# Routing both feed-forward layers through one-expert tiles in three phases of tokens

## The chip, the cores and the metric

One core of a Trainium2 chip runs the whole program in one launch. The metric is the device time of that launch in microseconds. Three runs of the kernel before gave 777.83, 778.22 and 781.39 us; the median is 778.22.

## The reference, cut to what matters

A wavelet step turns eight images into rows, 32 text rows are added to each, and 8 x 288 = 2304 tokens of width 256 result. Four blocks follow, each added to its input after a layer norm: an attention per position over the images, a mixture of experts, a grouped-query attention, and a second mixture of experts. The two mixtures are what changes:

```python
# layer 0: of 2 groups of 4 experts the better one, then 2 of its 4 experts
scores = sigmoid(x @ router_weight.T)          # 2304 x 8
comb   = one_hot(top2) * score / sum           # a weight of its own for each token
y      = (silu(x @ w_gate[e]) * (x @ w_up[e])) @ w_down[e]     # inner width 128
out    = sum_e comb[:, e] * y[e] + shared(x)   # one shared expert of width 128
# layer 1: the 2 best of 8; the weight is the mean over all tokens of that expert
wmean[e] = sum(topw of e) / count(e)
out      = sum_e where(chosen, wmean[e] * y[e]) + shared(x)    # shared width 256
```

All products are in float32 quality: each operand is split into a high part (float32r) and a remainder, and three products are summed.

## The kernel before, in words

The tokens lie in 18 tiles of 128 (NT), in 6 groups of 3 (NG, GT); `h` holds them all in SBUF. Every engine runs its own program in order, and semaphores join them. `split3` (L1630 to L1636) issues the three products. Positions are spread over partitions, so the projection of an image for the second attention needs all 18 tiles.

Layer 0's mixture is dense. `experts(0)` runs 54 units: 6 of the shared expert and, for each group, 8 routed ones. A unit is 12 matmuls of 384 columns for gate and up (weights stationary) and, two units later, 9 products of 256 columns for down. ACT applies silu and rounds the gated product to its high part, VectorE multiplies (L1435), takes the remainder (L1440) and adds the result with the token's weight `cmb` to `h` (L1455), which is zero for experts not chosen. The routing (`choose_groups`, `compare`, `count`, `chosen`, `weigh`) is laid between the first six units. The statistics of finished groups are taken under the units of the next (`tile_stats`), so `before_last` normalises the first rows of the next stage before the last result is in.

Layer 1's mixture is routed already. `shared_experts` (12 units of half an expert, L1340 on VectorE, L1817 on PE) hides the routing: `sides` splits each token's two experts into a lower and a higher one, `running` and `places` (L1304) give every token a slot in each of two sides of 24 one-expert tiles, `tile_table` says which expert a tile has. GpSimd scatters the normalised rows with their token numbers to DRAM (`slots`, L641, 36 indirect DMAs of 128 rows). SP writes `h` with the shared result to the output (L517) and loads pairs of tiles (`xg`, L528). `chosen_experts` (L1856) runs the 24 pairs: transposes of the rows, gate and up, silu, transpose of the gated product, down. In each iteration PE first reads the next pair's two expert numbers into registers, then issues gate/up of pair i, the middle transposes of i-1, down of i-2 and the row transposes of i+2. ACT and VectorE take turns in weighting the results with the tile's mean weight into a ring `yb` (L804, L1413), and GpSimd adds them to the output in DRAM by token number (L651, 48 accumulating indirect DMAs).

The order on each queue is written by hand. On VectorE an instruction that waits holds everything behind it; `own.settle()` waits for its own earlier results. `keep_warm` and `warm_up` are products whose result nobody uses, which keep PE busy.

## Time and profile before

| | |
|---|---|
| median of three runs | 778.22 us |
| the profiled execution: time, span | 781.39, 779.6 us |
| its mean granted clock of PE | 0.954 |
| busy: PE, VectorE, ACT, POOL | 688.0, 513.2, 327.9, 242.1 us |
| DMA | 60.81 MB, mean 78 GB/s |

The stages in the trace: start and first attention to 121 us, layer 0's rows and logits to 146, its experts to 320, normalised rows to 337, second attention to 588, layer 1's rows to 609, its shared experts to 662, its pairs to 748, the rest of the writes to 779.6.

How it is read: busy time is the time in which an engine works on an instruction; PEld is the loading of weights beside PE. A timeline row is start, duration, engine, line of the kernel, operation, output<-input and shape, and in brackets the idle time before it and what ended it. `x3` is a count. The granted clock is a share of 2.4 GHz, so 0.50 is 1.2 GHz.

### The profile page before, as it was taken

To read this page: it belongs to the slowest core of one execution; us is meant where nothing else is said; L and a number is where in the kernel's file an instruction comes from. 1 tells how busy PE (TensorE), PEld (TensorE's weight loads), DVE (VectorE), ACT (ScalarE), POOL (GpSimd) and SP (SyncE) were. 2 spreads that over 40 slices of the span, in tenths; PEclk is the share of its full clock that TensorE was granted. 3 is DMA by queue.
4 is the path that set the end of the run, shared out by engine and by line. 5 is a ranking of instruction groups with operands and counts; after the bars stand their busy time and mean duration, and the time that the engine had idled before them with its cause. 6 is when DMAs were issued, how large, how long until landed. Compare 5 with 4: busy or idle time off the path is not lost.

```text
span 779.6 us, 13456 instructions
## 1 busy us (share of the span) xinstructions
PE 688.0 (88%) x4604; PEld 535.0 (69%) x4604; DVE 513.2 (66%) x1114; ACT 327.9 (42%) x599; POOL 242.1 (31%) x207
## 2 busy tenths in 40 slices
PE   5889996999999999999999999999998877888930
PEld 4569993799999999875544444434475777788830
DVE  7976767597777777847666666646778575455520
ACT  1234453533333333323677677656543322344420
POOL 0125652000000000044012533212262037788785
PEclk9999995999999999999999999969999999899975
DMA  8780000000000000046455466600230025788664
GB/s 321 288 292 1 1 1 0 2 1 1 1 0 0 0 0 0 1 116 139 62 107 101 96 103 97 106 13 17 63 154 0 1 83 180 235 152 151 106 74 54
DMA packets 37372, 60.81 MB, mean 78 GB/s; under 512 B 8284, under 2 KB 31484, under 8 KB 36680
## 3 DMA queue, kind: packets, MB, share of 16 engines
q1 hardware_dynamic: 23880, 46.30, 21.9%
q0 software_dynamic: 8640, 11.16, 8.4%
q10 hardware_dynamic: 4800, 2.66, 2.0%
q8 instruction: 32, 0.52, 0.3%
q14 instruction: 20, 0.16, 0.1%
HBM read 38.96 MB, written 27.60 MB: 85 GB/s over the span
## 4 chain that ended last, share of the span: by engine, by line
PE 70%; DVE 15%; issue 5%; ACT 3%; DMA 3%; POOL 3%; POOLq 0%; SPq 0%; DVEq 0%; ACTq 0%
PE PS L1634 14%; PE PS L1636 12%; PE PS L1635 12%; PE PS L2018 8%; PE PS L1993 5%; PE PS L2002 5%; PE PS L2026 3%; POOL out_tokens L651 2%; PE PS L2109 2%; DVE MX L1542 1%; PE PS L1873 1%; DVE stats L1083 1%; PE PS L1642 1%; PE PS L1732 1%; DVE xn L1092 1%
## 5 line engine op out<-in xcount | busy, mean ns | idle before, releaser
L1542 DVE TENSOR_REDUCE MX<-PS 128x2 f32<-128x576 f32 x144 | 108.5, 755 | 62.5 <-PE PS L2002 61.5
L884 ACT ACTIVATE PR<-PS 96x768 f32<-96x768 f32 x144 | 115.9, 807 | 59.4 <-PE PS L1993 57.2
L651 POOL DMA_INDIRECT out_tokens<-yb,ids x48 | 74.3, 1548 | 17.7 <-issue 13.4
L1634 PE MATMUL PS<-xTh,W0h 128*128 (+1 forms) x216 | 73.1, 338 | 0.3 <-DVE aa L1435 0.3
L1636 PE MATMUL PS<-xTl,W0h 128*128 (+1 forms) x216 | 72.7, 337 | 0.0
L1635 PE MATMUL PS<-xTh,W0l 128*128 (+1 forms) x216 | 72.7, 337 | 0.0
L1455 DVE SCALAR_TENSOR_TENSOR h<-PS,cmb,h 128x256 f32 (+1 forms) x162 | 68.4, 478 | 5.1 <-issue 1.2
L2018 PE MATMUL PS<-PR,VA 128*32 128x288 f32 x768 | 69.0, 435 | 0.6 <-ACT yr L918 0.6
L581 POOL MEMSET neg<- 2x576 f32 x1 | 0.6, 569 | 198.6 <-DVE h L1455 198.6
L2002 PE MATMUL PS<-KS,QS 48*128 48x288 f32 x288 | 54.9, 377 | 7.3 <-DVE MX L1542 7.1
L1993 PE MATMUL PS<-QS,KS 50*96 50x384 f32 x288 | 60.8, 420 | 0.4 <-DVE MX L1542 0.4
L1993 PEld LDWEIGHTS PS<-QS,KS 50*96 50x96 f32 x288 | 23.5, 160 | 50.2 <-ACT PR L884 26.5
L823 ACT ACTIVATE sg<-PS 128x384 f32<-128x384 f32 x54 | 26.4, 489 | 67.3 <-PE PS L1636 67.2
L1435 DVE TENSOR_TENSOR aa<-sg,PS 128x384 f32<-128x384 f32 x54 | 29.9, 553 | 35.8 <-ACT sg L823 35.7
L591 POOL TENSOR_TENSOR ql<-qf,qh 128x288 fp32r<-128x288 f32 x24 | 19.0, 798 | 110.3 <-ACT qh L855 110.2
L641 POOL DMA_INDIRECT slots<-xaug,posI x36 | 35.9, 997 | 55.5 <-issue 54.9
L827 ACT ACTIVATE ah<-aa 128x384 fp32r<-128x384 f32 x54 | 28.4, 526 | 46.4 <-DVE aa L1435 46.4
L2002 PEld LDWEIGHTS PS<-KS,QS 48*128 48x128 f32 x288 | 28.2, 191 | 27.1 <-DVE MX L1542 13.4
L1634 PE MATMUL PS<-W0h,ah 128*128 128x256 f32 x162 | 45.6, 281 | 0.9 <-DVE al L1440 0.9
L1636 PE MATMUL PS<-W0l,ah 128*128 128x256 f32 x162 | 45.8, 283 | 0.0
L1635 PE MATMUL PS<-W0h,al 128*128 128x256 f32 x162 | 45.6, 282 | 0.0
L1634 PEld LDWEIGHTS PS<-xTh,W0h 128*128 128x128 f32 x216 | 40.5, 188 | 0.6 <-DVE aa L1435 0.5
(319 smaller groups left out, 1757.1 us busy)
## 6 DMA issues: line engine op xcount, KB each, us to landing
slots<-in_pads SPq DMA_DIRECT2D x2, 3168.0 KB, 17.7
xg<-slots SPq DMA_DIRECT2D x24, 264.0 KB, 3.4
QS<-scrH SPq DMA_DIRECT2D x28, 144.0 KB, 4.5
W1raw<-in_w SPq DMA_DIRECT2D x2, 1920.0 KB, 9.3
W0raw<-in_w SPq DMA_DIRECT2D x1, 3456.0 KB, 11.4
scrH<-qh SPq DMA_DIRECT2D x8, 432.0 KB, 2.5
scrL<-ql SPq DMA_DIRECT2D x8, 432.0 KB, 2.7
wD<-in_wD SPq DMA_DIRECT2D x1, 2304.0 KB, 11.7
```

The costliest lines, as they stand in the source:

```text
L641: pool.indirect_dma_start(slots[:, :], row_at(ap=posI[:, c, j:j + 1], axis=0), xaug[:, j, :], None, bounds_check=NTILE * P - 1, oob_is_err ...
L651: pool.indirect_dma_start(out[:, :], row_at(ap=ids[:, q, a:a + 1], axis=0), yb[:, q % NYR, a, :], None, bounds_check=TOK + SLOT * P - 1, o ...
L884: A_(PR[0:KT, ca:cb + 1:cb - ca, :], PS[0:KT, b:b + 2, 0:CW], ACT.Exp).then_inc(s["e_exp"], 1)
L1435: V.tensor_tensor(aa[:, b], sg[:, b], PS[:, 2 + b, 0:GW], ALU.mult).then_inc(s["u_mul"], 1)
L1455: ins = V.scalar_tensor_tensor(out=hj, in0=PS[:, b + t // 2, (t % 2) * D:(t % 2) * D + D], scalar=cmb[:, ds(g * GT + t, 1), e:e + 1].squee ...
L1542: V.tensor_reduce(MX[:, hf, z:z + NSH // 2 + 1:NSH // 2], PS[:, b:b + 2, 0:POS], AX_X, ALU.max).then_inc(s["e_mx"], 1)
L1634: M(out_, wh, xh, start=(start and c == 0), stop=False)
L1635: M(out_, wl, xh, start=False, stop=False)
L1636: ins = M(out_, wh, xl, start=False, stop=(stop and c == n - 1))
L1993: ins = M(PS[0:KT, 2 * (U % 2) + a, 0:CW], KS[i % NQB][r, g * POS + kt * KT:g * POS + kt * KT + KT], QS[i % NQB][r, g * HQ + cc * CW:g * H ...
L2002: ins = M(PS[:, bank + a, 0:POS], QS[i % NQB][r, c * P:c * P + P], KS[i % NQB][r, g * POS:g * POS + POS], start=True, stop=True, tile_posi ...
L2018: ins = M(PS[32 * hh:32 * hh + 32, 6, 0:POS], VA[i % 2][:, kt, Y_G[n], :], PR[:, c0:c0 + 3, :].rearrange("p c w -> p (c w)")[:, hh * POS:h ...
```

## The change

Both mixtures now run the same routed code, `shared_experts(L)` and `chosen_experts(L)`; the dense `experts` is gone. The tokens are routed in three phases of 6, 9 and 3 tiles (PHG = 2, 3, 1 groups). In a phase of n tiles both choices of a token share one order of slots: 2n + 7 one-expert tiles hold every split over 8 experts, so 19 + 25 + 13 = 57 tiles, run as 29 pairs (58 tiles) in each layer, whatever the data. Results are stored by SP in slot order in a DRAM tensor `results`; GpSimd gathers the two rows of each token (36 gathers a layer, in a ring of 6 tiles), and VectorE adds them to `h` with the token's two weights (`combine`). `COMBINE` says in which iteration of the pair loop a tile is combined: ten of the 18 within the loop, eight behind it. The output is written from `h` at the end. Layer 0's statistics follow each combination, and its last rows are normalised group by group. The logits come in token order from PE (`logits`, the router's weights moving), so that ACT's copies and the transposes back go. `slots` and `results` are filled once at the start (4 DMAs of 3.7 MB instead of 2 of 3.2 MB).

Cut to its core:

```diff
-NSHARED = {0: NG, 1: 2 * NG}
+HALVES = (1, 2)
+PHG = (2, 3, 1)
+NPH = len(PHG)
+J0 = [GT * sum(PHG[:n]) for n in range(NPH)]
+NJ = [GT * n for n in PHG]
+PTL = [2 * n + NE - 1 for n in NJ]
+T0 = [sum(PTL[:n]) for n in range(NPH)]
+PARTS = ((0,), (1, 2))
+NPAIR = (sum(PTL) + 1) // 2
+NXG = 4
+NYR = 4
+NGB = 6
+AHEAD = 7
+RANK_N = (3, 4)
+COMBINE = [15, 16, 17, 18, 19, 20, 27, 28, 29, 30] + [NPAIR + 2] * 8
...
 SP
+        def chosen_experts(L):
+            def pair_in(q):
+                for n in range(phase_of(2 * q), phase_of(2 * q + 1) + 1):
+                    if n not in landed:
+                        sp.wait_ge(s[f"r_s{n}"], 16 * 2 * NJ[n] * (L + 1))
+                        landed.append(n)
+                if q >= NXG:
+                    sp.wait_ge(s["r_T"], L * NPAIR + q - NXG + 1)
+                sp.dma_start(xg[L][:, q % NXG, :, :], slots[...])
+            def pair_out(q):
+                sp.wait_ge(s[f"r_ye{q % 2}"], uses(L, 2, q % 2) + q // 2 + 1)
+                sp.dma_start(results[...], yb[L][:, q % NYR, :, :]).then_inc(s[f"d_y{q % NYR}"], 16)
+            for q in range(AHEAD):
+                pair_in(q)
+            for q in range(NPAIR):
+                pair_out(q)
+                if q + AHEAD < NPAIR:
+                    pair_in(q + AHEAD)
...
 POOL
+        def chosen_experts(L):
+            for n in range(NPH):
+                pool.wait_ge(s["n_xn"], STAGE[FFN[L]] + sum(PHG[:n + 1]))
+                pool.wait_ge(s["f_pos"], NPH * L + n + 1)
+                for j in range(J0[n], J0[n] + NJ[n]):
+                    for c in range(2):
+                        pool.indirect_dma_start(slots[:, :], row_at(ap=posI[:, c, j:j + 1], axis=0), xaug[:, j, :], None, ...)
+            for n in range(NPH):
+                last_pair = (T0[n] + PTL[n] - 1) // 2
+                for b in range(NYR):
+                    pool.wait_ge(s[f"d_y{b}"], 16 * (uses(L, NYR, b) + (last_pair - b) // NYR + 1))
+                for j in range(J0[n], J0[n] + NJ[n]):
+                    wait(pool, s["r_cmb"], NT * L + j - NGB + 1)
+                    for c in range(2):
+                        pool.indirect_dma_start(gb[L][:, j % NGB, c, :], None, results[:, :], row_at(ap=posI[:, c, j:j + 1], axis=0), ...)
-                pool.indirect_dma_start(out[:, :], row_at(ap=ids[:, q, a:a + 1], axis=0), yb[:, q % NYR, a, :], None,
-                                        bounds_check=TOK + SLOT * P - 1, oob_is_err=True, compute_op=ALU.add)
...
 VectorE, between the units of the shared experts
+                if n == 0:
+                    places(0, early)          # ahead of the first gated product
+                if n == RANK_N[L]:
+                    own(V.tensor_copy(ranks[:, :, :], PS[:, 2 + n % 2, ...]))
+                if n == 0:
+                    tile_table(0)
+                    choose(L, 1)
+                if n == 1:
+                    compare(L, 1, 0, NE // 2)
+                if n == 2:
+                    compare(L, 1, NE // 2, NE)
+                    select(1)
+                if n == RANK_N[L]:
+                    for ph, a in zip(PARTS[1], after):
+                        places(ph, ranks[:, a:a + NJ[ph] + 1, :])
+                        tile_table(ph)
+                if n == RANK_N[L] + 1:
+                    shares((1e-20, 1e-8)[L])
...
+        def combine(L, j):
+            dve.wait_ge(s[f"d_g{j % NGB}"], 32 * (L * (NT // NGB) + j // NGB + 1))
+            own(V.scalar_tensor_tensor(out=h[:, j, :], in0=gb[L][:, j % NGB, 0, :], scalar=wgt[:, 0, j:j + 1], in1=h[:, j, :], op0=ALU.mult, op1=ALU.add))
+            own.settle()
+            V.scalar_tensor_tensor(out=h[:, j, :], in0=gb[L][:, j % NGB, 1, :], scalar=wgt[:, 1, j:j + 1], in1=h[:, j, :], ...).then_inc(s["r_cmb"], 1)
+        def combine_stats(j):
+            combine(0, j)
+            dve.wait_ge(s["r_cmb"], j + 1)
+            own(bn(j, h[:, j, :]))
...
+        moments(0, CUT)
+        invert(0, CUT)
+        images_rows(0)
+        images_rows(1)
+        for g in range(PHG[0], NG):
+            for j in range(g * GT, g * GT + GT):
+                if COMBINE[j] >= NPAIR + 2:
+                    combine_stats(j)
+            own.settle()
+            moments(g * GT, GT)
+            low("e", g - 2, g % 2 * 2)
+            invert(g * GT, GT)
+            images_rows(g)
...
 PE
+        def rank(part, R):
+            for ph in PARTS[part]:
+                a, n = J0[ph] + ph, NJ[ph]
+                M(R[ph], lt[:, :], sel[:, a:a + n + 1, :], start=True, stop=False)
+                for j in range(n):
+                    M(R[ph][:, j + 1:n + 1, :], ones[:, :], sel[:, a + j:a + j + 1, :].broadcast_to([P, n - j, NE]), ...)
+            for n in range(nf * NG):
+                gate_up(n)       # n == 0: waits for f_sel, f_raw and issues rank(0); n == RANK_N[L]: rank(1)
+                if n >= LAG and (n - LAG) % nf == nf - 1:
+                    down((n - LAG) // nf)
```

## Rows read from the trace of the kernel before

**Rows 1.** page: the chain that ended last, by line

```profile
PE PS L1634 14%; PE PS L1636 12%; PE PS L1635 12%; PE PS L2018 8%; PE PS L1993 5%; PE PS L2002 5%; PE PS L2026 3%; POOL out_tokens L651 2%; PE PS L2109 2%; DVE MX L1542 1%; PE PS L1873 1%; DVE stats L1083 1%; PE PS L1642 1%; PE PS L1732 1%; DVE xn L1092 1%
```

**Rows 2.** windows: us, busy (count) PE, PEld, DVE, ACT, POOL, clock, DMA share, GB/s

```profile
146.00:170.00 24.00, 23.74 (x152) 23.19 (x152) 18.40 (x59) 8.20 (x17) 0.00 (x0) 1.00 0.00 1
...
170.00:318.00 148.00, 147.84 (x982) 147.63 (x980) 113.00 (x253) 48.66 (x96) 0.00 (x0) 1.00 0.00 0
...
318.00:337.00 19.00, 16.80 (x103) 14.66 (x103) 17.32 (x51) 5.99 (x9) 0.82 (x2) 1.00 0.01 1
...
609.00:662.00 53.00, 43.65 (x261) 41.02 (x261) 32.66 (x85) 13.70 (x27) 21.15 (x21) 0.94 0.26 93
...
669.00:748.00 79.00, 71.60 (x555) 65.75 (x556) 43.73 (x114) 36.80 (x91) 62.50 (x45) 1.00 0.76 142
...
748.00:779.60 31.60, 0.37 (x4) 0.16 (x2) 0.88 (x2) 0.84 (x2) 21.18 (x14) 0.56 0.53 62
```

**Rows 3.** timeline, PE, pairs: start us, busy us, engine, line, operation

```profile
662.39 2.02 PE L1873 MATMUL PS<-ident,xg 128*128 128x128 f32 x8 [0.65 <-DMA xg<-slots]
...
672.24 0.60 PE L1873 MATMUL PS<-ident,xg 128*128 128x128 f32 x4
...
740.08 0.60 PE L1873 MATMUL PS<-ident,xg 128*128 128x128 f32 x4
...
748.09 0.28 PE L1636 MATMUL PS<-W1l,ahr 128*128 x1
```

**Rows 4.** POOL's indirect DMAs: ns least/median/most, first and last start

```profile
L641 POOL DMA_INDIRECT slots<-xaug,posI x36: 978/982/1199, 634.5 to 680.1; - x36
...
L651 POOL DMA_INDIRECT out_tokens<-yb,ids x48: 1544/1548/1585, 681.4 to 771.6; - x48
```

**Rows 5.** page's DMA issues: out<-in, queue, count, KB, us to landing

```profile
slots<-in_pads SPq DMA_DIRECT2D x2, 3168.0 KB, 17.7
...
xg<-slots SPq DMA_DIRECT2D x24, 264.0 KB, 3.4
...
scrH<-qh SPq DMA_DIRECT2D x8, 432.0 KB, 2.5
...
slots<-xaug,posI POOLq DMA_INDIRECT x36, 2.8
...
out_tokens<-yb,ids POOLq DMA_INDIRECT x48, 3.8
```

**Rows 6.** timeline of DVE: first and last of 10 chained placing steps

```profile
630.08 0.42 DVE L1308 TENSOR_TENSOR more<-PS,srt 128x252 f32<-128x252 f32 x1 [1.00 <-PE PS L1636]
...
633.35 0.18 DVE L1327 TENSOR_SCALAR posI<-pos 128x36 int32<-128x36 f32 x1
```

**Rows 7.** timeline of DVE: a unit of the dense stage, with the idle before

```profile
155.10 0.56 DVE L1440 TENSOR_TENSOR al<-aa,ah 128x384 fp32r<-128x384 f32 x1 [0.59 <-ACT ah L827]
```

**Rows 8.** tile h: weighted additions and statistics, ns least/median/most

```profile
L1455 DVE SCALAR_TENSOR_TENSOR h<-PS,cmb,h x162: 472/476/487, 157.1 to 324.1; 128x256 f32 x120, 128x256 f32<-128x256 f32 x42
...
L1083 DVE BATCH_NORM_STATS2 stats<-h x72: 404/410/428, 40.2 to 590.0; 128x6 f32<-128x256 f32 x45, - x27
```

**Rows 9.** timeline of DVE: idle before the gated product of a pair

```profile
694.93 0.42 DVE L1401 TENSOR_TENSOR ar<-sgr,PS 128x256 f32<-128x256 f32 x1 [1.08 <-ACT sgr L789]
```

**Rows 10.** timelines, PE and DVE, layer 0's FFN to next projection

```profile
319.77 0.28 PE L1636 MATMUL PS<-W0l,ah 128*128 128x256 f32 x1
...
337.32 0.37 PE L1634 MATMUL PS<-xTh,a1h 128*128 128x288 f32 x1 [0.37 <-issue]
...
325.74 0.17 DVE L960 TENSOR_TENSOR mt<-stats 128x3 f32<-128x3 f32 x1
...
327.50 1.05 DVE L1092 TENSOR_SCALAR xn<-h,mv,rstd 128x256 f32<-128x256 f32 x3
```

**Rows 11.** windows around a PE idle of layer 1, columns as in rows 2

```profile
632.00:635.00 3.00, 0.14 (x1) 0.00 (x0) 2.90 (x7) 0.90 (x2) 0.45 (x1) 1.00 0.00 0
...
635.00:638.00 3.00, 2.62 (x13) 2.62 (x14) 2.31 (x7) 0.52 (x1) 2.39 (x3) 0.60 0.61 221
```

More of the change, by code:

```diff
@@ new lines, in build @@
+    sel = seq("sel", [P, NT + NPH, NE], cur=ak)
+    ranks = seq("ranks", [P, NT - CUT + len(PARTS[1]), NE], cur=ak)
+    more = seq("more", [P, NE, KTMAX], cur=ak)
+    ntile = seq("ntile", [P, NE], cur=ak)
+    below = seq("below", [P, NE, NE], cur=ak)
+    first = seq("first", [P, NPH, NE], cur=ak)
+    rbase = seq("rbase", [P, NE], cur=ak)
+    qmx = seq("qmx", [P, NT], cur=ak)
+    qsm = seq("qsm", [P, NT], cur=ak)
+    posI = seq("posI", [P, 2, NT], I32, cur=ak)
+    passed = seq("passed", [P, max(PTL), NE - 1], cur=ak)
@@ L375, in build @@
         sem(f"u_{n}")
-    for n in ("lg", "lgT", "lgt", "sig"):
-        sem(f"f_{n}")
     assert len(S) < 157, len(S)
@@ L388, in img, with phase_of, uses @@
         return t.rearrange("p (j c) -> p j c", j=NT)[:, :, ds(i * RG, RG)]
+    def phase_of(tile):
+        return max(n for n in range(NPH) if tile >= T0[n])
+    def uses(L, ring, n):
+        return L * ((NPAIR - n + ring - 1) // ring)
     def stack_in(eng, i, a):
@@ L936, in _ @@
         std(0, NT)
-        for g in range(NG + 1):
-            if g < NG:
-                high("p", g, 2 * (g % 3))
-            if g:
-                logits(1, g - 1, (g - 1) % 2, 6)
-            if g == 3:
-                A_(unit[:, :], unit[:, :], ACT.Sigmoid)
-        sigmoid(1, 7)
-        shared_experts()
-        chosen_experts()
+        prep(1, lambda g: 2 * (g % 3))
+        shared_experts(1)
+        chosen_experts(1)
     @block.vector
@@ new lines, in shared_experts @@
+            after = [J0[ph] - CUT + ph - 1 for ph in PARTS[1]]
+            for n in range(nf * NG):
+                if n == 0:
+                    dve.wait_ge(s["u_gu"], UB[L] + 1)
+                    places(0, early)
+                if n == RANK_N[L]:
+                    dve.wait_ge(s["u_gu"], UB[L] + n + 1)
+                    own(V.tensor_copy(ranks[:, :, :], PS[:, 2 + n % 2, GW:GW + (NT - CUT + len(PARTS[1])) * NE].rearrange("p (j e) -> p j e", e=NE)))
+                if L == 1 and n == SUM_N:
+                    dve.wait_ge(s["u_gu"], UB[L] + n + 1)
@@ new lines, in logits, with prep @@
+            ins.then_inc(s["f_lg"], 1)
+        def prep(L, bank):
+            c = FFN[L]
+            for g in range(NG + 1):
+                if g < NG:
+                    if g > 1:
+                        pe.wait_ge(s["n_lo"], STAGE[c] + g - 1)
+                    transpose_group(c, g, xaug[:, g * GT:g * GT + GT, :], bank(g))
+                if g:
+                    logits(L, g - 1)
+        def rank(part, R):
+            for ph in PARTS[part]:
+                a, n = J0[ph] + ph, NJ[ph]
+                r = R[ph]
+                M(r, lt[:, :], sel[:, a:a + n + 1, :], start=True, stop=False)
+                for j in range(n):
+                    M(r[:, j + 1:n + 1, :], ones[:, :], sel[:, a + j:a + j + 1, :].broadcast_to([P, n - j, NE]), start=False, stop=(j == n - 1))
```

892 lines of the change are left out of this document (352 added, 540 removed).

## The prediction

> **What bounds the kernel now.** I read the page's chain first: the three lines of the split product on TensorE (L1634 to L1636) are 38% of the span, and GpSimd's accumulating write L651 stands in it with 2% [rows 1]. So the time is TensorE's, stage by stage, except at the end. The windows by stage show where [rows 2]. Layer 0's dense FFN (54 units of one expert by three token tiles) keeps PE busy 23.74 of 24.00 and 147.84 of 148.00 us: it is TensorE's own pace, 172 us for 54 units, 3.19 us each. Layer 1's shared experts take 53 us with PE busy 43.65; there the routing on VectorE holds PE up. The 24 pairs of layer 1 run with PE busy 71.60 of 79 us. In the last 31.6 us PE works 0.37 us and POOL 21.18: that is the queue of accumulating writes. The timeline of PE gives the pair loop its pitch: the transposes of pair 3 start at 672.24 and those of pair 23 at 740.08, 67.84/20 = 3.39 us a pair; from the first transposes (662.39) to the last down product (748.37) it is 86.0 us for 24 pairs, and PE had to wait 0.65 us for data at its head [rows 3].
>
> **The change part by part, as a sum against the profiled execution** (span 779.6, time 781.39 us; its time is 3.2 us over the median of the runs, 778.22, so the sum is brought to the median at the end).
>
> *Layer 0, dense units to pairs.* Out go the 48 routed units, 48 x 3.19 = 153 us of PE; the six shared ones stay. In come 29 pairs. By the measured loop they take 86.0 + 5 x 3.39 = 103.0 us from the first transposes to the last down product [rows 3]: the same 12 gate/up, 4 + 2 transposes and 6 down products a pair.
>
> *Layer 0, shared stage.* Before, 6 units hid the routing at PE's pace (146 to 170 [rows 2]). Now places must be known before the first pair, and VectorE's chain is the stage. The 36 scatters were issued 1.30 us apart (45.6/35) and landed in 2.8 [rows 4, 5]. Ten chained placing steps over 252 elements took 3.45 us (630.08 to 633.53) [rows 6]; the new ones are under 100 elements, and I take 2.4 each for three phases, 0.75 for each of three tile tables. The group choice is 2.0, compares 0.85 + 0.95, the selection 1.3, shares and weights 2.8, and one copy of ranks with a wait for PE 2.5: in all 19.8 us (small steps like those at the two ends of rows 6, 0.18 to 0.42 each; an estimate, with 12 and 25 as its bounds). Before the first gated product PE needs gate, rank and up, 3.7 us. A unit's own gated product, rounding on ACT and remainder are about 1.77 us of VectorE's time, of which it idles 0.59 for ACT [rows 7]; six are 10.6. The last two down products are 2.0 and PE at half clock adds 2.5 (below). From a start at 147.5, 1.3 later than now, because the first phase's group choice (2.0) stands ahead of the last low half, this gives 147.5 + 19.8 + 3.7 + 10.6 + 2.0 + 2.5 = 186 for the first pair's transposes. The first phase's 12 scatters start at about 153.6 and have landed by 172; the second phase's 18 by 198, and pair 9, which needs them, comes at 186 + 30: both are hidden, with 14 and 15 us in hand. The doubled filling of scratch (14.8 instead of 6.3 MB) lies far ahead: two of 3.2 MB landed in 17.7 us [rows 5], so it ends near 85, and the first scatter comes at 153. Nothing.
>
> *Combining inside the loop.* Ten tiles are combined within the loop, at 2 x 0.476 + 0.41 us of statistics [rows 8], 1.40 with the waits between. VectorE sits idle 1.08 us before the gated product that follows an iteration in which it evicts results too [rows 9], longer where ACT evicts, and PE needs that product only an iteration later. So I take 0.5 us; the bounds are 0 and 10 x 0.4 = 4 us. Last down product: 186 + 103.0 + 0.5 = 289.5, against 320.05 before [rows 10]: 30.5 us gained.
>
> *Layer 0's tail.* Before, 17.3 us lay between that product and the first projection (337.32) [rows 10], since statistics of 15 tiles had been taken under the dense units. Now VectorE ends the loop 2.6 us after PE (tiles 8 and 9), then moments, root and two groups of normalised rows (to 6.3); then four groups, each with moments 0.89 (325.74 to 326.63), low half 0.87 (326.63 to 327.50) and rows 0.98 + 0.2 [rows 10], and ahead of that the combining of 0, 2, 3 and 3 tiles at 1.40: 3.0 + 5.8 + 7.2 + 7.2. That is 29.5; transposes, high and low of the last group are 3.0. So 32.6 us, 15.3 more. In layer 0 the gathers are hidden behind this chain: POOL issues the last one 16.5 after the product and it lands near 18, the chain asks for it at 22. Gain left in layer 0: 30.5 - 15.3 = 15.2, and less 2.0 for the clock.
>
> *The clock.* After a stretch with PE busy 0.14 of 3 us its granted clock averaged 0.60 over the next 3 us of nearly full work [rows 11], so such a gap costs 1 to 2 us of products at 1.2 GHz. I count 2.0 for the projections after the long tail and 2.5 in layer 0's shared stage. Net of layer 0: 13.2 us. Smaller edits (logits in token order, which save ACT's copies; no token numbers beside the rows; smaller constants) change a few tenths beside PE's transposes; I count them as nothing, and 1 us if they stood bare.
>
> *Layer 1's middle.* VectorE's routing there is about as long as before (I count 16 against 18 us: three placings instead of one, but no side tables, running sums or tile weights); PE's units set the end. First transposes at 661.7. Scatters start some 20 us earlier and the base rows are no longer written at that time, so the first loads are ready: 0.65 and 0.4 us of waits go. Last product: 661.7 + 103.0 - 0.4 = 764.3, against 748.4: 15.9 us later, which is the price of five more pairs.
>
> *Layer 1's tail.* Before, 31.2 us. Now POOL sets it. Results of pair 21 release the second phase: VectorE copies them out in iteration 23, ready 3.7 us into it (one pitch and a handover), and the store lands 3.2 later (between 2.5 and 3.4 [rows 5]), so POOL starts 7.2 after that iteration's begin; the last down product comes 21.7 after it (five pitches, and 4.75 for pair 28 to pass through the two later steps). From there 24 gathers follow in POOL's order, the last six behind the others although they wait for pair 28 only. No row has a gather. Nearest are the scatter, 0.98 us and 1.30 apart, and the accumulating write, 1.55 and 1.85 (1.92 with its first) apart [rows 4]; a gather accumulates nothing, so I take 1.29; the ends are 0.98, without any gap between them, which is 7.4 less, and 1.85. 7.2 + 24 x 1.29 - 21.7 = 16.5 us after the product the last one is issued, at 18.0 landed, combined at 19.1. Then the last rows go out (432 KB landed in 2.5, so 3 with the issue [rows 5]) and the execution ends 4.2 after a landing, as now (771.6 + 3.8 [rows 4, 5] to 779.6). 26.2 us: 5.0 less than before. Layer 1: 15.9 - 5.0 = +10.9.
>
> Whether VectorE slows the gathers is open. The 36 scatters ran beside VectorE's products and took 978 to 1199 ns [rows 4], so at most 0.22 us more than their median: 24 x 0.22 would be 5 us more in layer 1. I take nothing. The Trainium skill says that GpSimd writes its own DMAs' descriptors and is locked out of them while VectorE runs in a two-port mode ("DMA: Bandwidth & Descriptors", SWDGE vs HWDGE vs iDMA); By that rule, priced by the worst scatter, the time would be 781; the medians speak for 776.
>
> *Sum.* -13.2 + 10.9 = -2.3 us: 779.1 for this execution, x 778.22/781.39 = 775.9 us at the median. Differences under 0.5% (774.3 to 782.1) can't be told from no change; the forecast lies in that band, a little on the fast side.
>
> **The rivals.** *Gathers cost what accumulating writes do* (1.85 apart). For: the same queue, and the gather's rows are as long as the written ones. Against: the plain scatter's rows are as long too, and only the accumulating write was dear. Layer 1 gains 24 x 0.56 = 13.4; in layer 0 the same 13.4 less 4 of slack, 9.4. Result 775.9 + 22.8 = 798, slower. It decides from 1.53 us apart on.
>
> *VectorE's chains are shorter than my serial sum.* For: it was busy only 32.66 of 53 us in layer 1's shared stage [rows 2], and much of what I chain may overlap. If layer 0's shared stage takes 30 instead of 38.5 us and the tail's chain 5 less, the time is 776 - 13.5 = 762.
>
> *The combining stands in the pairs' way.* VectorE executes in order, and a gather that is late holds the next gated product and so PE. For: in every other pair there is about 1.1 us of idle for 1.4 of work [rows 9]. 0.4 us on 10 iterations of both layers and 1 us on some for a late gather give 8 to 14; 776 + 11 = 787. Against: gathers have 5 us in hand.
>
> **How the numbers follow.** Forecast 0.42, own range 766 to 786 (the bounds of combining, shared stage and clock): 0.15 of it faster, 0.20 within, 0.07 slower. Dear gathers 0.17, all slower. Shorter chains 0.24, all faster. Combining in the way 0.17: 0.04 within, 0.13 slower. So faster 0.39, same 0.24, slower 0.37. The range 760 to 797 leaves out half of the dear gathers and a third of the shorter chains' side.
>
> **What would show it.** Right: layer 0's first pair transposes near 186, its last down product near 290, the first projection 32 us behind; gathers 1.3 apart; layer 1's end 26 us behind its last product; a pair pitch of 3.4 in both. Wrong: gathers over 1.5 apart, PE idle in the loop with VectorE's weighted addition as the releaser, or a tail of layer 0 that ends with a gather's landing instead of VectorE's chain.

## The result, and the profile after

The changed kernel takes 786.39 us (median of 4 executions, 781.46 to 788.63); the kernel before, on the same chip, 778.19 (777.83 to 781.39). The ratio is 1.0098, 95% interval 1.0066 to 1.013: slower by 1%. Forecast were 775.9 us and no difference to be seen. Not what was expected, then: the time lies 10.5 us above the forecast, and the loss is real.

One thing has to be known before the two traces are laid side by side: the profiled execution of the changed kernel (span 779.7 us, time 781.46) is its fastest, that of before (779.6, 781.39) its slowest. Two equal spans hide a difference of 8.2 us in the medians, so stage lengths are compared over several kernels below. In some executions of a kernel the granted clock falls further and the time is more than 1.5% above that kernel's fastest: the ratios leave these out, and the traces of the control (span 794.8) and of v3 are of such executions.

The windows of the changed kernel by stage (us, busy time and count of PE, PEld, DVE, ACT, POOL, granted clock, DMA share, GB/s) answer to [rows 2]: layer 0's shared stage, its pairs, its tail, layer 1's preparation and shared stage, its pairs, its tail.

```profile
150.20:198.00 47.80, 35.73 (x169) 34.71 (x170) 27.26 (x101) 7.39 (x14) 21.55 (x22) 0.68 0.23 79
...
198.00:298.00 100.00, 91.55 (x698) 84.62 (x697) 61.22 (x127) 43.50 (x101) 37.89 (x39) 0.97 0.61 187
...
298.00:333.00 35.00, 21.39 (x98) 19.76 (x97) 29.66 (x94) 7.67 (x13) 14.06 (x15) 0.78 0.23 69
...
582.00:657.50 75.50, 68.96 (x419) 65.02 (x418) 50.56 (x164) 19.91 (x36) 32.92 (x33) 0.89 0.20 68
...
657.50:756.00 98.50, 89.40 (x698) 82.11 (x696) 58.65 (x120) 43.28 (x101) 27.75 (x28) 1.00 0.57 176
...
756.00:779.70 23.70, 0.03 (x1) 0.00 (x0) 8.97 (x19) 0.60 (x1) 13.30 (x13) 0.54 0.58 203
```

The dense stage of 148 us with PE full is gone; 100 us of pairs and two stages with PE waiting stand in its place. The granted clock is 0.68 in layer 0's shared stage and 0.78 in its tail, where it was 1.00 before. The page's chain by line names lines that stood nowhere in the forecast's sum as terms of their own, against [rows 1]: L1758 (the ranking products) with 2%, L1737 and L1735 (the logits) with 2 and 1%: 5% by the page's rounded shares, some 39 us of the span. (Before, the logits went through the split-product lines L1634 to L1636, so the page cannot show them apart.)

```profile
PE PS L1588 10%; PE PS L1590 8%; PE PS L1589 8%; PE PS L1941 8%; PE PS L1916 5%; PE PS L1925 5%; PE PS L1837 3%; PE PS L1949 3%; PE PS L2032 2%; PE PS L1722 2%; DVE stats L1077 2%; PE PS L1758 2%; PE PS L1737 2%; DVE MX L1501 2%; PE PS L1735 1%
```

**The ranking products.** The timeline of PE in layer 0's shared stage (start, busy us, engine, line, operation, count, idle before and its releaser):

```profile
152.30 0.51 PE L1756 MATMUL PS<-sel,lt 128*128 128x56 f32 x2
...
152.60 2.69 PE L1758 MATMUL PS<-sel,ones 128*128 128x48 f32 x12
...
171.37 0.72 PE L1756 MATMUL PS<-sel,lt 128*128 128x80 f32 x2 [5.06 <-DVE sel L1233]
...
171.88 3.93 PE L1758 MATMUL PS<-sel,ones 128*128 128x72 f32 x18
...
175.66 0.61 PE L1756 MATMUL PS<-sel,lt 128*128 128x32 f32 x2
...
176.09 1.43 PE L1758 MATMUL PS<-sel,ones 128*128 128x24 f32 x6
...
177.37 0.67 PE L1588 MATMUL PS<-xTh,W0h 128*128 128x384 f32 x1
```

A float32 product leaves two records. The first ranking holds PE from 152.30 to 155.14, the second from 171.37 to 177.37: 6.0 us for 28 records of some 0.21 us, each over 24 to 80 columns only, while VectorE waits. The waits of VectorE from 147 to 199 (engine, line waited for: us in total, times, longest) show it:

```profile
DVE ranks L1346 <- PE PS L1590: 8.4, 1, 8.4
...
DVE more L1245 <- PE PS L1590: 6.7, 1, 6.7
```

**The logits and the clock.** Twelve products a group, each with a 128x128 weight load for 16 or 8 columns. The windows of this stretch, columns as above:

```profile
134.00:138.00 4.00, 4.00 (x21) 4.00 (x21) 2.15 (x5) 0.82 (x2) 0.00 (x0) 0.50 0.00 0
...
154.00:158.00 4.00, 4.00 (x16) 4.00 (x16) 0.49 (x3) 0.49 (x1) 0.00 (x0) 0.50 0.02 4
...
158.00:162.00 4.00, 4.00 (x19) 4.00 (x18) 3.02 (x13) 0.98 (x2) 1.19 (x1) 0.70 0.00 0
...
174.00:178.00 4.00, 4.00 (x19) 4.00 (x20) 0.00 (x0) 0.00 (x0) 1.94 (x2) 0.50 0.27 98
```

PE is recorded as busy for every microsecond, and the granted clock is 0.50, the 1.2 GHz level, from 134 to 160. In the timeline it rises at 160, during the wide products (384 columns) of the second unit, whose starts come 0.32 us apart before and 0.17 after. Before the change the trace has this stretch at the full clock from 138 on ([rows 2] shows it from 146).

Layer 1's preparation has the same logits. Before the change its window is at the full clock; in the changed kernel the first 39.4 us behind the last residual addition are at 0.78:

```profile
588.33:609.00 20.67, 17.31 (x102) 10.37 (x100) 15.40 (x40) 8.86 (x15) 1.34 (x1) 1.00 0.00 0
...
582.10:621.50 39.40, 37.83 (x207) 35.06 (x206) 26.21 (x93) 11.59 (x19) 7.28 (x7) 0.78 0.05 17
```

**What came as forecast.** The timeline's pair transposes of pair 0, pair 3 (layer 1) and pair 28 answer to [rows 3]:

```profile
198.04 1.27 PE L1837 MATMUL PS<-ident,xg 128*128 128x128 f32 x5
...
664.77 0.49 PE L1837 MATMUL PS<-ident,xg 128*128 128x128 f32 x3
...
747.57 0.60 PE L1837 MATMUL PS<-ident,xg 128*128 128x128 f32 x4
```

From 664.77 to 747.57 are 25 pitches of 3.31 us; forecast were 3.39. The gathers, which no row of before had shown, as a line of their tile (ns least, median, most, first and last start), and the page's lines of the store of results and of the two fillings of scratch:

```profile
L611 POOL DMA_INDIRECT gb<-results,posI x72: 1008/1015/1267, 242.9 to 772.1; - x72
```

```profile
results<-yb SPq DMA_DIRECT2D x58, 256.0 KB, 2.3
...
slots<-in_pads SPq DMA_DIRECT2D x2, 3712.0 KB, 25.2
...
results<-in_pads SPq DMA_DIRECT2D x2, 3712.0 KB, 35.4
```

1.015 us each, landed in 3.1; in POOL's timeline of layer 1's tail they start 1.32 apart:

```profile
760.25 1.01 POOL L611 DMA_INDIRECT gb<-results,posI  x1 [0.30 <-DMA results<-yb]
...
772.12 1.02 POOL L611 DMA_INDIRECT gb<-results,posI  x1 [0.30 <-issue]
```

So a gather costs what a scatter does [rows 4], the rival of dear gathers (1.85 apart) is out, and the cheap end, 0.98, too. The fillings of scratch took 25.2 and 35.4 us per 3.7 MB (the slowest landed near 84, forecast 85) and ended long before the first scatter at 160.8.

### The profile page after: what moved, and what is told of

Its sections match the earlier page's. It is cut to its first block, busy times and chain, and to the rows that moved or that the text cites. A ratio compares the mean times of both kernels' runs of the same rounds, so it can differ in the third digit from the quotient of the medians.

```text
span 779.7 us, 13864 instructions
## 1 busy us (share of the span) xinstructions
PE 669.3 (86%) x4528; PEld 523.5 (67%) x4528; DVE 509.7 (65%) x1160; ACT 323.9 (42%) x604; POOL 277.3 (36%) x268
## 4 chain that ended last, share of the span: by engine, by line
PE 65%; DVE 21%; issue 6%; DMA 3%; ACT 2%; POOL 1%; SPq 0%; POOLq 0%; DVEq 0%; ACTq 0%
PE PS L1588 10%; PE PS L1590 8%; PE PS L1589 8%; PE PS L1941 8%; PE PS L1916 5%; PE PS L1925 5%; PE PS L1837 3%; PE PS L1949 3%; PE PS L2032 2%; PE PS L1722 2%; DVE stats L1077 2%; PE PS L1758 2%; PE PS L1737 2%; DVE MX L1501 2%; PE PS L1735 1%
## 5 line engine op out<-in xcount | busy, mean ns | idle before, releaser
L611 POOL DMA_INDIRECT gb<-results,posI x72 | 73.6, 1023 | 135.0 <-DMA results<-yb 114.5
L602 POOL DMA_INDIRECT slots<-xaug,posI x72 | 71.6, 994 | 98.6 <-DVEq L1265 77.9
L1398 DVE TENSOR_TENSOR xsl<-PS,xsh 128x512 fp32r<-128x512 f32 x58 | 40.0, 691 | 29.0 <-ACT xsh L788 28.6
L788 ACT ACTIVATE xsh<-PS 128x512 fp32r<-128x512 f32 x58 | 34.4, 595 | 26.6 <-PE PS L1837 26.5
L1588 PE MATMUL PS<-W1h,xsh 128*128 x116 | 35.5, 306 | 8.8 <-issue 5.6
L1588 PE MATMUL PS<-W0h,xsh 128*128 x116 | 36.3, 313 | 7.5 <-issue 6.6
L1837 PE MATMUL PS<-ident,xg 128*128 128x128 f32 x232 | 35.7, 280 | 0.0
L1589 PE MATMUL PS<-W0h,xsl 128*128 x116 | 33.4, 288 | 0.0
L1590 PE MATMUL PS<-W0l,xsh 128*128 x116 | 33.4, 288 | 0.0
L1590 PE MATMUL PS<-W1l,xsh 128*128 x116 | 32.8, 283 | 0.0
## 6 DMA issues: line engine op xcount, KB each, us to landing
slots<-in_pads SPq DMA_DIRECT2D x2, 3712.0 KB, 25.2
results<-in_pads SPq DMA_DIRECT2D x2, 3712.0 KB, 35.4
```

The source lines that it names most:

```text
L602: pool.indirect_dma_start(slots[:, :], row_at(ap=posI[:, c, j:j + 1], axis=0), xaug[:, j, :], None, bounds_check=NTILE * P - 1, oob_is_err ...
L611: pool.indirect_dma_start(gb[L][:, j % NGB, c, :], None, results[:, :], row_at(ap=posI[:, c, j:j + 1], axis=0), bounds_check=NTILE * P - 1 ...
L1398: V.tensor_tensor(xsl[:, q % 2], PS[:, q % 2, :].rearrange("p (a k c) -> p a k c", a=2, k=KC), xsh[:, q % 2].bitcast(F32), ALU.subtract).t ...
L1588: M(out_, wh, xh, start=(start and c == 0), stop=False)
L1589: M(out_, wl, xh, start=False, stop=False)
L1590: ins = M(out_, wh, xl, start=False, stop=(stop and c == n - 1))
```

## The experiments

The changed kernel ran again, and ten variants of it. Every ratio is to the kernel before on the same chip; the medians are of all executions, on three chips, so differences are taken from the ratios. The second table takes the stages out of the profiled execution of each: when the first gate product of layer 0 starts, from there to the first pair's transposes, the pairs to the end of the last down product, the tail to the first projection of the attention; the attention to layer 1's last residual addition; layer 1 from there to its first pair, its pairs, its tail to the end.

| kernel | median us | ratio [95%] |
|---|---|---|
| changed, again (ctl) | 788.86 | 1.0106 [1.0074, 1.0138] |
| bfloat16 ranks (v1) | 772.57 | 0.9908 [0.9883, 0.9933] |
| wide filler products (v2) | 790.14 | 1.0149 [1.0127, 1.0171] |
| both (v3) | 793.31 | 1.0010 [0.9971, 1.0048] |
| logits wide, layer 0 (v8) | 776.49 | 0.9980 [0.9956, 1.0005] |
| logits wide, both layers (v14) | 770.84 | 0.9895 [0.9856, 0.9934] |
| the same and bfloat16 ranks (v11) | 757.50 | 0.9752 [0.9718, 0.9786] |
| v1 and a warm tail (v10) | 770.65 | 0.9913 [0.9886, 0.9941] |
| v1 and two phases (v5) | 764.47 | 0.9824 [0.9777, 0.9872] |
| v11 and two phases (v12) | 753.52 | 0.9689 [0.9655, 0.9724] |
| v12, additions earlier (v13) | 754.89 | 0.9705 [0.9669, 0.9741] |

| trace | first gate | shared 0 | pairs 0 | tail 0 | attention | to pair, 1 | pairs 1 | tail 1 |
|---|---|---|---|---|---|---|---|---|
| changed | 150.2 | 47.8 | 100.2 | 34.6 | 249.3 | 75.4 | 98.5 | 23.7 |
| ctl | 153.5 | 48.0 | 99.2 | 34.8 | 255.1 | 81.8 | 98.6 | 23.7 |
| v1 | 153.2 | 39.7 | 100.5 | 34.8 | 246.5 | 76.5 | 98.8 | 23.7 |
| v2 | 156.2 | 47.6 | 99.1 | 34.9 | 246.4 | 80.2 | 98.5 | 23.7 |
| v3 | 155.9 | 38.9 | 100.5 | 34.9 | 261.0 | 78.1 | 98.5 | 23.6 |
| v8 | 145.3 | 45.3 | 100.0 | 34.0 | 246.1 | 80.4 | 98.6 | 23.8 |
| v14 | 144.9 | 48.8 | 100.2 | 34.8 | 246.6 | 70.0 | 98.4 | 25.2 |
| v11 | 147.5 | 38.4 | 99.2 | 33.5 | 246.5 | 67.5 | 98.3 | 24.2 |
| v10 | 153.7 | 39.9 | 100.5 | 33.2 | 247.1 | 71.5 | 98.5 | 23.7 |
| v5 | 151.0 | 43.7 | 86.4 | 39.1 | 254.2 | 72.5 | 85.3 | 33.4 |
| v12 | 150.0 | 42.9 | 86.6 | 39.1 | 246.4 | 66.7 | 85.2 | 35.0 |
| v13 | 148.2 | 44.2 | 86.6 | 39.2 | 247.5 | 68.3 | 86.6 | 33.4 |

**Control.**

> The changed kernel once more, unchanged: the control for the runs beside it. Its profiled execution had a span of 779.7 us, its others 784.5 to 786.8. Theory: the loss of about 1% against the kernel before stands, ratio 1.005 to 1.014, and a second trace shows the same two stretches of half clock in layer 0 (134 to 160 and 168 to 181). Rival: the loss is scatter between executions; then the ratio's interval takes in 1.000.

The loss stands, and layer 0's two stretches of half clock are there (134 to 162, 172 to 184). What differs between two traces of the same code is the granted clock: the windows of the control from 360 to 390 (attention) and 590.6 to 630 (layer 1's preparation):

```profile
360.00:390.00 30.00, 29.55 (x138) 16.32 (x142) 15.79 (x25) 13.43 (x21) 1.59 (x2) 0.62 0.39 72
...
590.60:630.00 39.40, 37.78 (x172) 34.73 (x171) 22.14 (x74) 9.66 (x15) 3.08 (x3) 0.65 0.01 4
```

At 0.62 and 0.65 of the clock with PE as busy as ever: 5.8 us in the attention and 6.4 in layer 1 over the other trace. The pairs and the tails agree within 1.0 us. The two are not alike: the attention is at 0.62 in few traces, but layer 1's preparation took 80.2 and 80.4 us in v2 and v8 too, which have the same code there. The changed kernel's own profiled execution, with 75.4, was the lucky one.

**bfloat16 ranks.**

> Ranking products only: their three operands (0/1 selection, triangle, ones) are bfloat16, exact for these values, so each of the 21 products a layer is one pass with one weight load instead of two. In the trace of the changed kernel the 14 products of the second ranking occupy PE from 171.4 to 177.4 while VectorE waits 8.35 us for them, the 7 of the first 2.9 us while VectorE waits 6.4 (layer 1) for them. Theory A (these products, 42 records of 0.2 us each a layer, are the mis-sized term): the passes halve or better, so 1 to 2 us less before the first placing and 3 to 4.5 before the second in layer 0, some 3 in layer 1; first pair transposes of layer 0 near 192.5 instead of 198.0; total 6 to 10 us less than the control (ratio to before about 1.000). Rival B (only the granted clock counts; at half clock the shared unit's wide products take their place): 0 to 2.5 us less.

```diff
-    sel = seq("sel", [P, NT + NPH, NE], cur=ak)
+    sel = seq("sel", [P, NT + NPH, NE], BF16, cur=ak)
+    lt_b = seq("lt_b", [P, P], BF16, cur=ak)
+    ones_b = seq("ones_b", [P, P], BF16, cur=ak)
-                M(r, lt[:, :], sel[:, a:a + n + 1, :], start=True, stop=False)
+                M(r, lt_b[:, :], sel[:, a:a + n + 1, :], start=True, stop=False)
-                    M(r[:, j + 1:n + 1, :], ones[:, :], sel[:, a + j:a + j + 1, :]...
+                    M(r[:, j + 1:n + 1, :], ones_b[:, :], sel[:, a + j:a + j + 1, :]...
```

2.0% less than the control by the ratios, some 15 us: more than the 6 to 10 of theory A, and the rival B (0 to 2.5) is out. The first pair comes at 192.9, where theory A put it (192.5). PE's timeline of the second ranking, same columns:

```profile
171.77 0.25 PE L1761 MATMUL PS<-sel,lt_b 128*128 128x80 bf16 x1 [5.06 <-DVE sel L1238]
...
171.82 0.52 PE L1763 MATMUL PS<-sel,ones_b 128*128 128x72 bf16 x9
...
172.20 0.19 PE L1761 MATMUL PS<-sel,lt_b 128*128 128x32 bf16 x1
...
172.23 0.22 PE L1763 MATMUL PS<-sel,ones_b 128*128 128x24 bf16 x3
```

From the start of these 14 products to the next gate product it is now 0.54 us (171.77 to 172.31) instead of 6.0, and VectorE's waits from 150 to 194 (placing, then the copy of the ranks) fall from 6.7 and 8.4 us:

```profile
DVE more L1250 <- PE PS L1595: 4.1, 1, 4.1
...
DVE ranks L1351 <- PE PS L1595: 2.9, 1, 2.9
```

The direct part is 8 us in layer 0's shared stage: 39.7 against 47.8, 48.0 and 47.6 in the three traces with float32 ranks and the same logits (changed, ctl, v2). In layer 1 it is some 4: 76.5 against 80.2 and 80.4 in v2 and v8, though the changed kernel's own trace had 75.4. The attention gives nothing to count: 246.5 is what v2 and v8 have too, and the control's 255.1 belongs to its execution. That leaves some 3 us that these traces do not place.

The Trainium skill says ("TensorE: Matmul & The Clock Gate", section Weight-path perf modes — Fast Weight Load (FWL) and DoubleRow) that a load of 128 weights is sped up, about twofold by measurement, where its type is not fp32. The weight loads of the second ranking, in the changed kernel and here, both at a granted clock of 0.50, differ by more than that:

```profile
171.75 3.96 PEld L1758 LDWEIGHTS PS<-sel,ones 128*128 128x128 f32 x18
...
171.78 0.47 PEld L1763 LDWEIGHTS PS<-sel,ones_b 128*128 128x128 bf16 x9
```

0.22 us a load against 0.05. The direction agrees, but the type and the number of passes changed together, so no run here shows that rule by itself.

**Wide products added.**

> Three added 384-column products of data already there, results unused, behind the logits of each group from the second on, in layer 0's preparation only (15 products, 0.16 us each at full and 0.32 at half clock: 2.4 to 4.8 us more work). Theory C (the half clock from 134 to 160 follows from PE being occupied by products of 16 and 8 columns, whose time is weight loading): the granted clock is 1.00 from about 142 on, the logits take 1.5 instead of 2.6 us a group, the first placing comes at 152 to 155 instead of 157.4, the first pair of layer 0 at 193 to 196; total 1 to 5 us less than the control. Rival B: the clock does not rise for them; then the added work costs 3 to 5 us and the placing comes at 160 or later.

```diff
                 if g:
                     logits(L, g - 1)
+                if L == 0 and g > 1:
+                    for _ in range(3):
+                        M(PS[:, 0, 0:GW], xTh[:, 0, 0:P], xTh[:, 0, 0:GW], start=True, stop=True)
```

The clock did not rise. Windows of this kernel, columns as above:

```profile
134.00:138.00 4.00, 4.00 (x20) 4.00 (x19) 2.81 (x7) 0.81 (x1) 0.00 (x0) 0.50 0.02 4
...
146.00:150.00 4.00, 4.00 (x19) 3.90 (x18) 1.93 (x12) 0.60 (x1) 0.00 (x0) 0.50 0.00 0
```

0.50 from 134 to 162; the first scatter comes at 166.6 (control 164.0), and the kernel is 0.4% slower than the control. Theory C in this form is refuted: some wide products between the small ones do not bring the clock back, and their time is simply added.

**Both.**

> Both edits together: bfloat16 ranking products and the 15 wide products. Theory (two separate causes, additive): first pair of layer 0 at 188 to 191, near the 186 that was predicted; total 8 to 13 us less than the control, ratio to before 0.993 to 0.999. Rival: they overlap (at full clock the ranking products are cheap enough): no more than the better one of the two alone gives.

The two do not add up: the first pair is at 194.8 (expected 188 to 191), and the ratio 1.001 is 1.0% below the control's, half of what bfloat16 ranks give alone. Ten of the 13 executions took 790 us or more, hence the median of 793.3; in v1 and v2, which have one of the two edits each, none lay that far from the rest. The shared stage is short as in the bfloat16 kernel (38.9), but the attention of the profiled execution took 261.0 us. It is less than the better one alone gives, as the rival allowed; the 15 products cost time and bring nothing back. Why this pair of edits so often meets the low clock in the attention is not shown.

**The logits in the old form, layer 0.**

> The logits of layer 0 alone back in the form of the kernel before: the 16 router columns are the stationary operand, three token tiles (384 columns) the moving one, 4 products a group instead of 12 of 16 or 8 columns with a 128x128 weight load each; then a copy on ScalarE and three transposes back. Ranking stays fp32. Theory C (the small products keep PE occupied at half clock, 2.6 us a group): PE's part per group falls to some 1.3 us, the granted clock rises some 15 us sooner than 160, the second ranking runs as before; first gated product to first pair about 47 us less 1 to 3, from the last attention product to the first pair 4 to 8 us less; total 3 to 8 us less than the control's 788.9, ratio to before 1.001 to 1.009. Rival: transposes and normalisation set this stage (VectorE 3.93 of 4 us busy at its head), the logits are hidden: within 2 us of the control.

```diff
-                for k in range(KC):
-                    M(all_, xTh[:, k, z], rwx[L][:, k, :], start=(k == 0), stop=False)
-                for k in range(KC):
-                    ins = M(high, xTl[:, k, z], rwx[L][:, k, 0:NE], start=False, stop=(k == KC - 1))
+            for k in range(KC):
+                M(PS[0:2 * NE, 1, 0:GW], rwx[L][:, k, :], xTh[:, k, z], start=(k == 0), stop=False)
+            for k in range(KC):
+                ins = M(PS[0:NE, 1, 0:GW], rwx[L][:, k, 0:NE], xTl[:, k, z], start=False, stop=(k == KC - 1))
...
+            A_(lgT[:, g % 2], PS[0:2 * NE, 1, 0:GW], ACT.Copy).then_inc(s["f_lgT"], 1)
...
+                ins = nc.tensor.transpose(PS[:, 7 - part, a:a + 2 * NE], lgT[:, g % 2, t * P:t * P + P], ident[0:2 * NE, 0:2 * NE])
```

1.3% less than the control, some 10 us and more than the 3 to 8 expected. Most of it lies ahead of the first gate product (145.3 against 150.2 and 153.5), 2.5 to 2.7 in the shared stage. (The form is that of the kernel before, not its count: that one ran six products a group with 8 router columns each.) Windows of this kernel, columns as above:

```profile
134.00:138.00 4.00, 4.00 (x23) 2.33 (x22) 2.64 (x7) 2.28 (x4) 0.00 (x0) 0.72 0.02 4
...
138.00:142.00 4.00, 3.31 (x23) 1.99 (x23) 3.62 (x12) 3.68 (x7) 0.00 (x0) 1.00 0.00 0
```

PE gets the same logits in fewer busy microseconds, and the clock is 1.00 from 138 on. A group's logits in its timeline, two records each for the high and the low half and three for the way back, took some 1.2 us:

```profile
138.87 0.52 PE L1757 MATMUL PS<-xTh,rwx 128*16 128x384 f32 x2
...
139.23 0.51 PE L1759 MATMUL PS<-xTl,rwx 128*8 128x384 f32 x2
...
139.67 0.35 PE L1768 MATMUL PS<-ident,lgT 16*128 16x16 f32 x3
```

In the changed kernel the four records of one tile fill 0.86 us (137.60 to 138.46), three times that a group:

```profile
137.60 0.57 PE L1735 MATMUL PS<-rwx,xTh 128*128 128x16 f32 x2
...
138.03 0.57 PE L1737 MATMUL PS<-rwx,xTl 128*128 128x8 f32 x2
```

So in this stretch the form matters, and three wide products added behind twelve small ones do not help: with the router stationary the work shrinks to what PE can do in its gaps, and the clock comes back; with the tokens stationary PE and its weight loads are busy all the time (4.00 of 4 us each, against 3.31 and 1.99). Whether the clock is lifted by the width of the products or by the gaps' going to other work, these runs do not tell apart.

**The four corners.**

> The fourth corner of the two edits: wide logits in both layers, ranking products left fp32. So far: neither 788.9, bfloat16 ranks 772.6, both 757.5. If the two causes are independent: 788.9 - (772.6 - 757.5) = 773.8 (771 to 777). If they overlap (with the clock up, the fp32 ranking costs less, since its 42 records a layer are shorter at full clock): below 771.

> bfloat16 ranking and the wide logits in both layers (layer 1's transposes then rotate over two pairs of banks instead of three). If both causes are real and additive: bfloat16 alone gave 772.6, so 763 to 769 (ratio 0.980 to 0.988). Rival: the logits were hidden in layer 0 and in layer 1 the third pair of banks mattered: 772 to 776.

Neither edit 1.0106, logits 0.9895, ranks 0.9908, both 0.9752. Alone the logits give 2.1% and the ranks 2.0%; together 3.5%, some 28 us. The missing 0.6% would be an overlap (in v14 VectorE waits 4.8 instead of 6.7 us for the first float32 ranking), but the four intervals together leave it open by 0.7% either way, so it is not shown. The expectation of 763 to 769 for both was too careful by 6 us.

Both layers count. Between v8 and v14 only layer 1's logits differ: the ratio falls by 0.8%, and the way to layer 1's first pair from 80.4 to 70.0 us. The windows behind the last residual addition, v8 and then v14:

```profile
570.70:610.10 39.40, 37.83 (x173) 34.95 (x172) 22.26 (x74) 9.89 (x16) 3.40 (x3) 0.65 0.01 4
...
575.30:610.00 34.70, 30.17 (x178) 22.27 (x176) 26.83 (x96) 14.00 (x25) 7.81 (x7) 1.00 0.05 19
```

In the control the same stretch was at 0.65 too, in the changed kernel at 0.78. Over all traces the way to layer 1's first pair is 71.5 to 81.8 us with the narrow logits and 66.7 to 70.0 with the wide ones; the clock behind the last residual addition is 0.65 to 0.87 with the narrow, 1.00 (v14, v11), 0.95 (v12) and 0.85 (v13) with the wide. So the low clock there comes mostly with the narrow form. With both edits (v11) VectorE's waits for the rankings in layer 0, ranks and placing, are down to:

```profile
DVE ranks L1361 <- PE PS L1605: 2.9, 1, 2.9
...
DVE more L1260 <- PE PS L1605: 1.1, 1, 1.1
```

**A warm tail.**

> bfloat16 ranking, and 56 more filler products of 384 columns in layer 0's tail, where PE waits 2.6, 5.4 and 4.1 us for VectorE's normalised rows (WARM_E from 22, 5, 5, 5, 9 to 22, 16, 32, 25, 9); all fit into those waits at full clock. Theory D (the idle tail is what sends the projections, and in some executions the first 10 to 40 us of the attention, to half clock; attention stage 246 to 261 us from run to run): first projections at full clock, 1.5 to 3 us less, and the spread of the times shrinks; median 768 to 771 against 772.6 for bfloat16 alone. Rival: the clock in the attention falls for another reason; then within 1 us, or up to 2 slower because fillers delay the transposes.

```diff
-WARM_E = [22, 5, 5, 5, 9]
+WARM_E = [22, 16, 32, 25, 9]
```

Half of theory D holds. The windows of the first projections, v1 and then this kernel:

```profile
327.00:331.00 4.00, 4.00 (x23) 4.00 (x22) 1.37 (x3) 0.45 (x1) 0.23 (x1) 0.71 0.00 0
...
327.00:331.00 4.00, 3.66 (x27) 3.69 (x28) 1.91 (x5) 1.27 (x3) 1.48 (x2) 1.00 0.02 4
```

With PE kept busy in the tail the projections run at full clock, and the tail takes 33.2 instead of 34.8 us, as expected. In the time that does not show: ratio 0.9913 against 0.9908. The other half fails: one execution in eight still took 782.6, so what throws the clock down in some attentions is not this gap alone.

**Two phases.**

> bfloat16 ranking and two phases of 12 and 6 token tiles instead of three of 6, 9 and 3: 31 + 19 = 50 one-expert tiles, 25 pairs instead of 29 a layer. By the measured pitch of 3.35 us the four pairs give back 13.4 us in each layer. Against it: the first 24 scatters (31.7 us at 1.32) must have landed before the first pair (layer 0: 161 + 32 + 2.4 = 195 against 193), all of the first phase's logits must be there before its ranking (2 to 4 us later), and in layer 1 the 12 gathers of the last phase start only after the last result has been stored: tail 30 to 33 us instead of 23.9. Sum: -13.4 + 5 in layer 0, -13.4 + 3 + 8 in layer 1: 756 to 766. Rival (tails and scatters eat what the pairs give): 770 or more.

```diff
-PHG = (2, 3, 1)
+PHG = (4, 2)
-PARTS = ((0,), (1, 2))
+PARTS = ((0,), (1,))
-COMBINE = [15, 16, 17, 18, 19, 20, 27, 28, 29, 30] + [NPAIR + 2] * 8
+COMBINE = [21, 22, 23, 24, 25, 25, 26] + [NPAIR + 2] * 11
```

0.8% less than with bfloat16 ranks alone, inside what was expected. In the traces the pairs give back 14.1 and 13.5 us, the tails take 4.3 and 9.7, layer 0's shared stage 4.0.

> bfloat16 ranks, wide logits in both layers, and two phases (12 and 6 token tiles, 25 pairs instead of 29). With bfloat16 alone two phases gave 8.1 us (772.6 to 764.5), out of 26.8 that eight pairs of 3.35 us are worth: layer 0's tail was 39.8 instead of 35.6 us, layer 1's 33.7 instead of 23.9. The same here: 757.5 - 8 = 749 (747 to 752). Rival: the wide logits bring the last group of the first phase later (copy and transposes back stand behind them), so its ranking, the 24 scatters and the first pair come later: 752 to 757.

753.5: the rival's 752 to 757, not 749. On top of the wide logits two phases are worth 0.6% (0.9689 against 0.9752). Layer 0's first gate product comes 2.5 us later, its shared stage takes 4.5 more, the tails 5.6 and 10.8; the pairs give 12.6 and 13.1. It is the fastest version, 3.1% below the kernel before.

> As the run of two phases, with the weighted additions of the first phase placed earlier in the loop (nine tiles at iterations 20 to 26 instead of seven at 21 to 26). Two fewer in layer 0's tail, at 1.40 us each: 2.8 us less there. Against it the third rival of the prediction: VectorE holds up the pair loop, 0.4 us at each of four further iterations. Total 1 to 2.5 us less than that run; if the additions stand in the way, equal or up to 2 us more.

```diff
-COMBINE = [21, 22, 23, 24, 25, 25, 26] + [NPAIR + 2] * 11
+COMBINE = [20, 20, 21, 22, 23, 24, 25, 26, 26] + [NPAIR + 2] * 9
```

No gain: 0.9705 against 0.9689, a difference inside the intervals. In the traces layer 1's pairs took 86.6 instead of 85.2 us (layer 0's did not change), and layer 0's tail stayed at 39.2 although two additions fewer stood in it: VectorE now waits 1.4 us in it for a gather, and 0.9 longer for ScalarE than in v12.

## Why the prediction was wrong

By its own steps, forecast against the trace of the changed kernel:

| step | forecast | measured |
|---|---|---|
| first gate product, layer 0 | 147.5 | 150.2 |
| first scatter | 153.6 | 160.8 |
| first pair | 186 | 198.0 |
| its pairs to the last product | 103.5 | 100.2 |
| tail of layer 0 | 32.6 | 34.6 |
| attention, with the clock's 2.0 | 253.0 | 249.3 |
| spacing of gathers | 1.29 | 1.32 |
| layer 1, last residual to first pair | 73.4 | 75.4 (v2, v8: 80.2, 80.4) |
| pairs of layer 1 | 102.6 | 98.5 |
| tail of layer 1 | 26.2 | 23.7 |

**The step that failed is layer 0's shared stage, with the logits ahead of it**, and in it three terms. First, the ranking: "Before the first gated product PE needs gate, rank and up, 3.7 us" and "one copy of ranks with a wait for PE 2.5". I had counted products and not records and weight loads. 3.7 was 7.2 (from 150.2 to VectorE's first placing step at 157.4): 2.8 of ranking, and gate and up at half clock, 2.1 and 2.3. 2.5 was 8.4, of which the ranking is 6.0. Second, the logits "in token order", put among the smaller edits at nothing, "1 us if they stood bare". Against 12 weight loads a group I had set the saved copies and nothing else; that term was worth 2.1% of the time, some 16 us: 10 by layer 0's logits (v8), and the rest by layer 1's, whose way to the first pair I had left as it was. Third, the clock: 2.5 us were set down for a PE that idles while VectorE routes. The idle came as described, but the longer half-clock stretch, 134 to 160, had PE without a gap.

The runs show that these are the causes. bfloat16 ranks alone bring the shared stage to 39.7 us; with both repaired (v11) it is 38.4 against the forecast 38.5, and the first pair comes at 185.9 against 186. That the two ends agree to a tenth is luck: the first gate product of v8, v14 and v11, whose logits in layer 0 are the same, came at 145.3, 144.9 and 147.5.

**Why the miss is 10.5 us and not more or less.** Stage by stage the changed kernel's trace is only 2.4 us above the forecast (span 779.7 against 779.6 less 2.3): 12.0 late at the first pair, 2.0 each in layer 0's tail and layer 1's way to its first pair, and 13.6 won back by pairs, attention and layer 1's tail. Another 4.9 lie between this execution and the median, about what layer 1's preparation cost in the traces of v2 and v8, and 3.2 are the scaling to the median of before. So the time lies inside the range of 760 to 797 by errors that cancelled, not because the terms held.

**The errors on the other side** are seen best in v11: 757.5, 18 below the forecast for the same structure. Three terms account for most of it. The pairs: 99.2 and 98.3 us instead of 103.5 and 102.6, as the loop's pitch fell by 0.08 us and its head is shorter (pair 3 begins 7.2 us behind pair 0, before 9.85), 8.6 us over both layers. Layer 1's way to the first pair, with routing in three phases and the logits wide: 67.5, against the 73.4 that I had left unchanged. And the attention: 246.1 to 247.5 in eight of the ten variants' traces, against 251.0 in the profiled execution of before, the slowest of its runs, to which the sum was made. The scaling to the median was meant to cover that and gave 3 us.

**The tails.** Layer 0's was right in kind and size: PE's timeline shows it waiting for VectorE's normalised rows, never for a gather.

```profile
314.25 1.52 PE L1722 MATMUL PS<-ident,xn 128*128 128x128 f32 x6 [2.31 <-DVE xn L1086]
...
321.41 1.51 PE L1722 MATMUL PS<-ident,xn 128*128 128x128 f32 x6 [4.04 <-DVE xn L1086]
...
328.56 1.51 PE L1722 MATMUL PS<-ident,xn 128*128 128x128 f32 x6 [4.11 <-DVE xn L1086]
```

It was 2 us longer; with PE kept busy in it (v10) it was 1.6 shorter than in v1, so most of that is the half clock at its end. Layer 1's was 2.5 shorter: the last gather started at 772.1, 16.1 us behind the last product (forecast 16.5), and what follows it took 7.6 instead of 9.7.

**The rivals.** Dear gathers: out (1.32). Shorter chains on VectorE: not borne out, since with PE's delay gone (v11) the stage is as long as the serial sum said. Additions in the way of the pairs: the ten placed by the change cost nothing in the pitch (3.31). None of the three was the mechanism that decided. That VectorE in a two-port mode locks GpSimd out of writing its descriptors ("DMA: Bandwidth & Descriptors", section SWDGE vs HWDGE vs iDMA, in the Trainium skill) would have lengthened the gathers beside VectorE's work. The trace shows no such thing, the slowest of 72 took 1.27 us against a median of 1.015; whether VectorE ran in that mode it does not show.

**What stays open.** Why in some executions the clock falls to half early in the attention (control 0.62 from 360 to 390), though that code is the same in all of them: filling the gap ahead of it did not end it. The six executions with both repairs lie closer together (756.1 to 762.5) than the control's (784.5 to 796.7), but the five of v2, which has the small products, lie closer still (788.5 to 791.1); that these products set it off is not shown. Nor is it shown why the same layer 1 code took 75.4, 80.2, 80.4 and 81.8 us.

## What to carry over

Price a matmul by its weight loads and passes, not by its columns: a float32 product over 24 columns left two records of 0.21 us here, and for values of 0 and 1, which bfloat16 holds exactly, it cost about a tenth of that. Keep the small matrix stationary and let the long one stream, even if the result has to be copied and transposed back: here that was worth 2.1%. When a stage's busy share is 100% look at its granted clock before calling it PE's own pace, and when a change removes a long dense stage, ask what the stages behind it inherit.
